# A two-layer selective-scan stage: ScalarE's 16 scalings split around two exponentials, the first spreads copied by GpSimd instead of DMA, odd pairs folded before even pairs

**Profiler page.** One profiled execution on the slowest core, in us unless ns is written; L12 is line 12 of the kernel. 1 busy time (PEld: TensorE's weight loads), 2 busy tenths in 40 slices (PEclk: granted clock), 3 DMA queues, 4 the chain that ended last, 5 costly groups with the idle time before them and its releaser, 6 DMA issues.

```text
span 796.5 us, 7580 instructions; the slowest of 8 cores (788.1 to 796.5 us)
## 1 busy us (share of the span) xinstructions
PE 596.8 (75%) x2623; PEld 311.2 (39%) x2623; DVE 548.1 (69%) x565; ACT 501.5 (63%) x897; POOL 353.1 (44%) x169
## 2 busy tenths in 40 slices
PE   7977548566576887755775674767898989889897
PEld 3443224232333134323342242322457844423454
DVE  1688579598689567866896886993355264598745
ACT  4687586578585176975756758742226564599952
POOL 0249558678577220965784785763114210000000
PEclk9887767868778699776877887777598989999999
DMA  9576424613532004653353362300000000000000
GB/s 263 170 175 145 107 57 107 154 54 106 131 80 53 0 1 115 144 148 69 80 134 90 92 150 64 95 11 0 0 1 1 1 1 1 0 1 1 2 1 8
DMA packets 15783, 55.99 MB, mean 70 GB/s; under 512 B 3040, under 2 KB 3424, under 8 KB 15488
## 3 DMA queue, kind: packets, MB, share of 16 engines
q1 hardware_dynamic: 15744, 55.50, 28.2%
HBM read 41.72 MB, written 1.18 MB: 54 GB/s over the span
## 4 chain that ended last, share of the span: by engine, by line
PE 42%; ACT 30%; DVE 14%; issue 9%; DMA 2%; POOL 1%; SPq 0%; DVEq 0%; ACTq 0%; POOLq 0%
ACT fourth L686 15%; PE P_y L1305 10%; DVE state L1013 8%; PE P_b L1391 7%; PE P_b L1305 3%; ACT P_m L713 3%; PE P_m L1305 2%; PE P_y L1629 2%; PE P_c L1305 2%; PE P_y L1316 2%; ACT delta L891 1%; ACT soft L891 1%; ACT spare L891 1%; ACT fourth L891 1%; POOL prod L524 1%
## 5 line engine op out<-in xcount | busy, mean ns | idle before, releaser
L686 ACT ACTIVATE fourth<-padded,b_turned 128x128 f32<-128x128 f32 x496 | 148.5, 389 | 57.1 <-PE P_b L1391 56.7
L1391 PE MATMUL P_m<-shared_weights,fourth 128*128 128x128 f32 x256 | 51.6, 367 | 123.3 <-DVE state L1013 115.0
L1013 DVE TENSOR_TENSOR_SCAN state<-P_m,fourth 128x1024 f32<-128x1024 f32 x32 | 73.2, 2288 | 85.0 <-ACT P_m L713 76.4
L524 POOL TENSOR_TENSOR prod<-prod,spare 128x1024 f32<-128x1024 f32 x44 | 102.8, 2357 | 28.9 <-DVE prod L1013 28.9
L1305 PE MATMUL P_y<-prod,shared_weights 128*64 128x512 f32 x288 | 97.2, 805 | 9.7 <-POOL prod L524 6.8
L1391 PEld LDWEIGHTS P_m<-shared_weights,fourth 128*128 128x128 f32 x256 | 41.1, 189 | 137.2 <-issue 130.2
L515 POOL TENSOR_TENSOR fourth<-soft,spare 128x1024 f32<-128x1024 f32 x21 | 49.6, 2364 | 66.9 <-DVE state L1013 45.8
L1013 DVE TENSOR_TENSOR_SCAN prod<-spare,P_m 128x1024 f32<-128x1024 f32 x32 | 72.9, 2278 | 3.1 <-PE P_m L1391 1.5
L1022 DVE TENSOR_TENSOR state<-state,P_c 128x1024 f32<-128x1024 f32 (+1 forms) x66 | 74.5, 1170 | 0.0
L1013 DVE TENSOR_TENSOR_SCAN prod<-spare,P_b 128x1024 f32<-128x1024 f32 x32 | 72.3, 2258 | 0.0
L1305 PE MATMUL P_y<-state,shared_weights 128*64 128x512 f32 x288 | 70.4, 606 | 0.0
(11 more groups left out here) (340 smaller groups left out, 1124.7 us busy)
## 6 DMA issues: line engine op xcount, KB each, us to landing
spare<-bc_store SPq DMA_DIRECT2D x86, 256.0 KB, 4.3
fourth<-bc_store SPq DMA_DIRECT2D x42, 256.0 KB, 4.2
soft<-soft SPq DMA_DIRECT2D x24, 256.0 KB, 4.9
lqhk<-delta SPq DMA_DIRECT2D x16, 256.0 KB, 5.0
shared_weights<-in_shared_w SPq DMA_DIRECT2D x1, 3892.0 KB, 24.8
delta<-delta SPq DMA_DIRECT2D x8, 256.0 KB, 6.2
entry_weights<-in_entry_w SPq DMA_DIRECT2D x2, 961.0 KB, 9.7
delta<-in_pick_w SPq DMA_DIRECT2D x1, 1024.0 KB, 11.2
```

What stands on the lines that cost most here:

```text
L524: last = nc.gpsimd.tensor_tensor(place(pair, dh), place(pair, dh), slots[load % 3], ALU.mult)
L686: last = nc.scalar.activation(turned_part(b, q), du_block(b), ACT.Identity, scale=b_turned[:, kk // 2, n:n + 1])
L1013: nc.vector.tensor_tensor_scan(place(pair, dh)[:, back], decay[:, back], drive[:, back], 0.0, ALU.mult, ALU.add).then_inc(scanned.sem, 1)
L1391: last = nc.tensor.transpose((P_m, P_b)[dh][:, b * 128:b * 128 + 128], turned_drive[:, dh, b * 128:b * 128 + 128], sw("ident"))
```

**Old kernel.**

| what | value |
|---|---|
| time, median of 3 runs | 796.57 us (795.75 to 825.15) |
| the profiled execution's own time | 798.34 us |
| its span, on the slowest core (core 5) | 796.5 us (the 8 cores 788.1 to 796.5) |
| busy in the span: PE, DVE, ACT, POOL | 596.8, 548.1, 501.5, 353.1 us |
| from 108 to 258 us (the later steps of layer 0): PE, DVE, ACT, POOL | 101.77, 125.20, 102.55, 110.78 us of 150 |
| granted TensorE clock in that stretch, as a share of full speed | 0.78 |
| a scan on VectorE, 128x1024, four groups of the page | 2288, 2278, 2258, 2265 ns each |
| two multiplications by C in one step on VectorE | 2.33 us |
| one scaling of 128x128 on ScalarE, mean | 389 ns (16 in a row take 4.79 us) |
| an exponential of 128x1024 on ScalarE | 1.10 to 1.14 us |
| a multiplication of 128x1024 on GpSimd | 2.36 us |
| share of the chain that ended last: PE, ACT, DVE | 42%, 30%, 14% |

**Computes.**

```python
def _selective_scan(u, delta, A, Bm, Cm, D):        # 4 directions k, 128 channels, 16 states n, 1024 steps l
    def step(h, inp):
        ut, dt, bt, ct = inp
        dA = jnp.exp(dt[..., None] * A)
        h = dA * h + dt[..., None] * bt[:, :, None, :] * ut[..., None]
        y = jnp.sum(h * ct[:, :, None, :], axis=-1)
        return (h, y)
...
    xs = jnp.stack([x_row, x_col, x_row[..., ::-1], x_col[..., ::-1]], axis=1)
    x_dbl = jnp.einsum('bkdl,kcd->bkcl', xs, x_proj_w)
    dts, Bs, Cs = jnp.split(x_dbl, [DT_RANK, DT_RANK + D_STATE], axis=2)
    dts = jnp.einsum('bkrl,kdr->bkdl', dts, dt_proj_w)
    delta = jax.nn.softplus(dts + dt_proj_b[None, :, :, None])
    out_y = _selective_scan(xs, delta, A, Bs, Cs, Ds.reshape(K, D_INNER))
```

**Change tried.** On ScalarE the 16 scalings for the next even pair are done in three parts: six, the exponential of the odd pair's first unit, four, its second exponential, six. At steps 0 and 4 and at the last step of a direction all 16 come after both exponentials; there the copy of the turned `du` stands between the exponentials. The copies of the column rows come before the first scalings of step 0, and `take_b(1)` at its end instead of at step 2. The first direction's spreads of `delta` and `du` are made by GpSimd copies, one after another, instead of six transfers in a queue; the small subtraction `second_part` goes from VectorE to GpSimd, with its source taken from `bc_rows`. TensorE folds the odd pair before the even one, turns `du` before the folds, does the last even fold of a layer after the four matmuls that prepare the join, and does up to two small matmuls with zero weights in each step (`hold_pace`).

The core of the diff:

```diff
+def sums_to(pair):
+    t, j = divmod(pair, PAIRS)
+    return t * UNITS + (2 * j if j % 2 and j + 1 < PAIRS else min(2 * j + 4, UNITS))
...
+        def spread(t, kk, dh, of_du=False):
+            if kk == 0:
+                low, high = (LOW_DU, HIGH_DU) if of_du else (LOW_STEP, HIGH_STEP)
+                return first_spread.sem, first_spread.at(t, high if dh else low)
+            low, high = (low_du, high_du) if of_du else (low_step, high_step)
+            return (high.sem, high.at(t, kk * 16)) if dh else (low.sem, low.at(t, kk * 32))
...
-                    sp.wait_ge(low_step.sem, low_step.at(t, (kk + 1) * 32))
+                    sp.wait_ge(*spread(t, kk, 0))
                     sp.dma_start(step_high[lower, kk, :], delta[upper, kk, :]).then_inc(high_step.sem, 16)
                 def upper_du(kk):
-                    sp.wait_ge(low_du.sem, low_du.at(t, (kk + 1) * 32))
+                    sp.wait_ge(*spread(t, kk, 0, of_du=True))
                     sp.wait_ge(du_mm.sem, du_mm.at(t, kk + 2))
                     sp.dma_start(du_high[lower, kk % 2, :], du_high[upper, kk % 2, :]).then_inc(high_du.sem, 16)
-                spread_steps(0)
-                spread_du(0)
                 store_rows(0)
-                upper_steps(0)
-                upper_du(0)
...
+                def second_part(c):
+                    rows = slice(32, 64)
+                    pool.wait_ge((part_row, part_col)[c].sem, t + 1)
+                    pool.wait_ge(bc_copied.sem, bc_copied.at(t, c + 1))
+                    nc.gpsimd.tensor_tensor(parts[rows, c, :], bc_rows[rows], parts[rows, c, :],
+                                            ALU.subtract).then_inc(part_two.sem, 1)
+                lower, upper = own
+                pool.wait_ge(delta_out.sem, delta_out.at(t, 2))
+                if t:
+                    pool.wait_ge(exp_out.sem, exp_out.at(t - 1))
+                for rows in own:
+                    last = nc.gpsimd.tensor_copy(step_low[rows, 0, :], delta[lower, 0, :])
+                last.then_inc(first_spread.sem, 1)
+                pool.wait_ge(first_spread.sem, first_spread.at(t, LOW_STEP))
+                pool.wait_ge(du_dve.sem, du_dve.at(t))
+                nc.gpsimd.tensor_copy(step_high[lower, 0, :], delta[upper, 0, :]).then_inc(first_spread.sem, 1)
+                for rows in own:
+                    last = nc.gpsimd.tensor_copy(du_low[rows, 0, :], du_high[lower, 0, :])
+                last.then_inc(first_spread.sem, 1)
+                pool.wait_ge(first_spread.sem, first_spread.at(t, LOW_DU))
+                pool.wait_ge(du_mm.sem, du_mm.at(t, 2))
+                nc.gpsimd.tensor_copy(du_high[lower, 0, :], du_high[upper, 0, :]).then_inc(first_spread.sem, 1)
+                pool.wait_ge(first_spread.sem, first_spread.at(t, HIGH_DU))
+                second_part(0)
+                pool.wait_ge(part_two.sem, part_two.at(t, 1))
                 drives(1)
+                pool.wait_ge(drive_out.sem, drive_out.at(t, 2))
+                second_part(1)
+                pool.wait_ge(part_two.sem, part_two.at(t))
...
-                    nc.scalar.copy(b_turned[:, c, :], P_c[:, 0:TB * 2 * NS]).then_inc(b_out.sem, 1)
-                def scale_du(pair, blocks):
-                    j = pair - t * PAIRS
-                    kk, m = divmod(j, MS)
-                    for b in blocks:
-                        for q in range(2):
-                            n = b * 2 * NS + NS * (kk % 2) + q * MS + m
-                            last = nc.scalar.activation(
-                                turned_part(b, q), du_block(b),
-                                ACT.Identity, scale=b_turned[:, kk // 2, n:n + 1])
-                    last.then_inc(scaled.sem, 1)
+                    nc.scalar.copy(b_turned[:, c, :], (P_y if c else P_c)[:, 0:TB * 2 * NS]).then_inc(b_out.sem, 1)
+                def scale_du(pair, a, z):
+                    kk, m = divmod(pair - t * PAIRS, MS)
+                    for i in range(a, z):
+                        b, q = divmod(i, 2)
+                        n = b * 2 * NS + NS * (kk % 2) + q * MS + m
+                        last = nc.scalar.activation(turned_part(b, q), du_block(b), ACT.Identity,
+                                                    scale=b_turned[:, kk // 2, n:n + 1])
+                    return last
...
-                    def next_drive():
-                        if m == MS - 2:
-                            act.wait_ge(du_mm.sem, du_mm.at(t, kk + 3))
-                            nc.scalar.copy(du_turned, image(P_c[:])).then_inc(du_act.sem, 1)
-                            act.wait_ge(du_act.sem, du_act.at(t, kk + 2))
+                    more, turns = j + 2 < PAIRS, m == MS - 2
+                    ahead = more and not turns and j not in (0, 4)
+                    if ahead:
                         act.wait_ge(drive_turned.sem, nth_unit(2 * (first + j) + 1))
-                        scale_du(first + j + 2, range(TB))
-                    if j and j + 2 < PAIRS:
-                        next_drive()
+                        scale_du(first + j + 2, 0, 6)
                     if j == 0:
                         take_step(1)
                     decay_of(j + 1, 0)
                     if j == 0:
                         take_step(2)
+                    if ahead:
+                        scale_du(first + j + 2, 6, 10)
+                    if more and turns:
+                        act.wait_ge(du_mm.sem, du_mm.at(t, kk + 3))
+                        nc.scalar.copy(du_turned, image(P_c[:])).then_inc(du_act.sem, 1)
                     decay_of(j + 1, 1)
                     if j == 0:
-                        next_drive()
-                    if j + 2 < PAIRS:
+                        act.wait_ge(proj_mm.sem, proj_mm.at(t))
+                        nc.scalar.copy(parts[0:64, 1, :], P_y[0:64]).then_inc(part_col.sem, 1)
+                        act.wait_ge(bc_written.sem, bc_written.at(t, 16))
+                        act.wait_ge(part_two.sem, part_two.at(t, 1))
+                        nc.scalar.copy(bc_rows[:], P_y[64:128]).then_inc(bc_copied.sem, 1)
+                    if more:
+                        if turns:
+                            act.wait_ge(du_act.sem, du_act.at(t, kk + 2))
+                        if not ahead:
+                            act.wait_ge(drive_turned.sem, nth_unit(2 * (first + j) + 1))
+                        scale_du(first + j + 2, 10 if ahead else 0, 2 * TB).then_inc(scaled.sem, 1)
                         decay_of(j + 2, 0)
                         decay_of(j + 2, 1)
                     if j == 0:
-                        act.wait_ge(proj_mm.sem, proj_mm.at(t))
-                        nc.scalar.copy(parts[0:64, 1, :], P_y[0:64]).then_inc(part_col.sem, 1)
-                        if t:
-                            act.wait_ge(bc_written.sem, bc_written.at(t - 1))
-                        nc.scalar.copy(bc_rows[0:64], P_y[64:128]).then_inc(bc_copied.sem, 1)
+                        take_b(1)
                     if j == 2:
                         softplus_rest()
-                        take_b(1)
...
-                    kk, m = divmod(pair - t * PAIRS, MS)
+                    j = pair - t * PAIRS
                     for dh in range(2):
                         last = half(P_y[dh * DH:dh * DH + DH], sw("fold"), place(pair, dh), halves[h],
-                                    start=m == 0 and kk in (0, 2), stop=m == MS - 1 and kk in (1, 3))
+                                    start=j in (1, 2 * MS + 1), stop=j in (2 * MS - 2, PAIRS - 1))
                         if h:
                             last.then_inc(summed.sem, 1)
+                def hold_pace():
+                    nc.tensor.matmul(P_y[0:DH, halves[1]], zeros[:], SW[:, 0:HALF], start=False, stop=False)
...
+                pe.wait_ge(part_two.sem, part_two.at(t, 1))
                 spread_c(first + 1)
+                pe.wait_ge(part_col.sem, part_col.at(t))
+                pe.wait_ge(bc_copied.sem, bc_copied.at(t))
+                project_turned(1, P_y)
                 for j in TURNED:
                     pair, (kk, m) = first + j, divmod(j, MS)
-                    if j + 2 < PAIRS:
-                        pe.wait_ge(scaled.sem, nth_pair(pair + 2))
-                        for dh in range(2):
-                            pe.wait_ge(scanned.sem, 2 * pair + dh + 3)
-                            turn_drive(pair + 2, dh)
+                    if j + 2 == PAIRS:
+                        break
+                    pe.wait_ge(scaled.sem, nth_pair(pair + 2))
+                    for dh in range(2):
+                        pe.wait_ge(scanned.sem, 2 * pair + dh + 3)
+                        turn_drive(pair + 2, dh)
+                        if dh == 0 and j not in (0, 2 * MS):
+                            hold_pace()
                     if j == 0:
-                        pe.wait_ge(part_two.sem, part_two.at(t))
```

(74 more changed lines are left out.)

**After the run.** Run time went down by 7.6%.

| | before | after |
|---|---|---|
| median of the runs, us | 796.96 (4 runs, 795.75 to 825.15) | 735.96 (4 runs, 734.91 to 738.02) |
| ratio to before, 95% interval | | 0.9242 [0.9211, 0.9274] |
| span of the slowest core, us | 796.5 | 733.0 |
| the other cores, us | 788.1 to 794.3 | 728.5 to 732.9 |

What follows compares the result with a forecast made beforehand. A loop through ScalarE, VectorE and TensorE sets the pace, no engine full. Gains of 27 us a layer, 54 for two, give 743 us, plus 3 allowed: 746 us, 728 to 770 at 8 in 10.

Steps and rivals of the forecast that it cites:

- The rival, TensorE's new order and clock: Experiments' rival, no chance given: with ScalarE's old order put back, plain steps stay below 11.4 us, time below 751 us.
- Turning steps: At the last step of a direction, exponentials come ahead of all scalings: 3 us back for each turn (9).
- Plain steps: With the scalings split, a step falls from 12.33 us to VectorE's 11.3; some ten a layer give 10 us.
- Step 4: Behind the softplus, where VectorE idles 7.78 us; exponentials go ahead of all the scalings, giving 5 us back.
- The layer's end: TensorE waits 3.37 us for GpSimd before the join's matmuls; those now fill that wait: 3 us.
- GpSimd's copies: First spreads become six GpSimd copies of about 1.0 us, replacing transfers; against a shorter transfer queue, nothing counted.
- Zero matmuls and handoffs: An allowance of 3 us for the whole kernel, taking the forecast from 743 to 746 us.
- The prediction's way to a slower kernel: GpSimd delays first products 10 us a layer, stretched transposes keep the loop at 12.4 us: 817 us; slower: 0.04.

**Why the prediction was right, and which of its terms were off.**

**The main cause.** The kernel became 61 us faster, 735.96 us for 796.96, because ScalarE no longer does all 16 scalings ahead of the odd pair's exponentials, so VectorE need not stand idle before the odd scan. Before, that wait summed to 76.4 us over the two layers; after, to 6.8. With the old order put back into the new kernel the time was 780.39 us, and the wait was 73.7 us again; with the new order alone in the old kernel it was 746.23 us in one run, and the wait 5.8 us. From either side the order is worth most of the change, 44 and 51 us of 61, though 13 of the 44 are plain steps that took longer than the old kernel's, with a zero matmul between the two banks' transposes.

**The rival, TensorE's new order and clock.** If the new order of the folds, the earlier turns of `du` and the zero matmuls brought the gain, a kernel that keeps them would keep it. The new kernel with ScalarE's old order keeps them all, and was only 17 us faster than the old one; the old kernel with ScalarE's new order has none of them, and was 51 us faster. The folds do add something: with ScalarE's order alone the odd scan still waited 12.9 us in all for the fold of the odd pair before it, and with odd pairs folded first that wait is 2.0 us.

**The time.** 746 us was forecast, in 728 to 770, and 736 measured. The mechanism held, a loop through ScalarE, VectorE and TensorE that becomes VectorE's own work; a plain step fell from 12.36 to 10.98 us. The forecast had 11.3 for it, the sum of the lengths of VectorE's rows; but each row starts some 0.08 us before the one ahead of it has ended (scans of 2.26 to 2.29 us start 2.17 to 2.20 us apart). Several terms were mis-sized, and that the sum came within 10 us is partly luck, as their errors cancelled:

- *Turning steps (the last step of a direction), 9 us a layer forecast.* The three gave 16.0 us in layer 0, 5.3 each, where 3 was forecast. ScalarE's order alone, in the old kernel, gave 3.4 each. The forecast left out that the copy of the turned `du` comes off the path: before, TensorE's folds of 3.58 us stood in the chain ahead of the turn of `du`, and now it is turned ahead of them. With ScalarE's old order in the new kernel a turning step took 14.9 to 15.0 us in layer 0, for 17.8 to 18.1 before. The new idle time behind each was 1.40 us at two of the three, for 2 to 3 forecast.
- *Plain steps, 10 us forecast for ten.* Nine gave 7.0 us and step 2 gave 1.3, because the steps behind turning ones took up to 13.32 us. The zero matmuls did that: without them those steps were 11.1 to 11.5 us.
- *Step 4, 5 us forecast.* 4.9 us, but the size is right in part by luck. The forecast had it from the exponentials going ahead of the scalings. In the new kernel with ScalarE's old order step 4 took 14.52 us, for 18.87 before and 13.99 after, so the other parts of the change give 4.35 us without it. By the traces that is the earlier copy of the turned column rows of B, for which ScalarE had been idle 5.30 us; the forecast does not mention it. ScalarE's order alone, in the old kernel, gave 3.5.
- *The layer's end, 3 us forecast.* 7.8 us. The forecast had the four joins fill TensorE's wait for GpSimd. With ScalarE's order alone, and the joins where they were, the end already fell from 21.12 to 15.26 us: the wait ahead of the fold was 0.89 us in place of 3.37, and the joins halved, from 8.0 to 4.2 us. Over the joins the granted clock was 0.50 before, and 1.00 in that run, in the kernel after, and without the zero matmuls. Of TensorE's two levels, 1.2 and 2.4 GHz, they were at the lower one before, behind 3.37 us of idle time and a fold of 3.68 us, and at the higher one after.
- *GpSimd's copies, nothing forecast.* They delayed the first scan by 4.55 us in layer 0 and 3.87 in layer 1. The copies themselves took 1.04 to 1.32 us each, near the 1.0 forecast; the loss is on VectorE, whose eight small scalings beside them took 5.31 us in place of 1.66. With the transfers back, and GpSimd nearly done before the scalings, they took 1.77 us and the kernel 730.61, so the net price was 5.4 us. In the kernel after two of the eight are stretched beside copies, to 1059 and 1057 ns, and one beside the subtraction, to 2362, where 282 is the median: by that some 1.6 us come from the copies and 2.1 from the subtraction. No run moved one of the two without the other. The prediction's way to a slower kernel had GpSimd delay the first products by 10 us a layer and the loop stay at 12.4 us; the delay came at under half of that size, and the loop did not stay.
- *Zero matmuls and handoffs, 3 us forecast.* The zero matmuls alone cost 14.4 us: without them the kernel took 721.55 us. Behind a turning step, where the granted clock was 0.53, one of them takes 1.97 us and delays the second bank's transposes by as much; VectorE's second scan of the step then waited 1.51 us for these. Some 9.9 us of it are in the six steps behind turning ones; the rest of the two layers' 13.6 us lies in pieces of under 1 us each.

Did the clock pay for the zero matmuls? Over the later steps of layer 0 it was granted at 0.79 with them and at 0.82 without (0.78 to 0.82 over the eight cores with them, 0.82 to 0.86 without), and a plain step with no idle time on VectorE was 10.98 us either way. The Trainium skill's page "TensorE: Matmul & The Clock Gate" (What's actually happening) says that activity releases the throttle; by that rule alone the zero matmuls would help, and in this pair of runs the granted clock did not rise with them.

**What to carry to other kernels.**

When two engines hand one buffer back and forth and neither is full, look for work in the queue that nobody waits for yet, standing ahead of work that another engine waits for: here cutting 4.79 us of scalings into three pieces around two exponentials filled VectorE without making any instruction shorter. Work put in to keep an engine's clock up belongs where nothing is waiting behind it, and deserves a run without it, because here it cost 14.4 us of a gain that would have been 75. When small copies move to an idle engine, read what the engine beside it does in the same microseconds; its rows, not the copies' own, showed most of the price.

**What the runs showed of the hardware that was not expected.**

VectorE's 128x128 scalings slow down beside GpSimd. In the kernel before, with GpSimd idle beside them, one took 278 to 289 ns. In the kernel after three of the first eight took 1059, 1057 and 2362 ns: they start during two of GpSimd's copies and its subtraction (2.39 us), and each ends 0.09 us after that instruction of GpSimd has ended, while the five others took 274 to 287. So each looks held until the whole instruction beside it is over. The spread for the kernel after is in this row, in which the durations are the shortest, the median and the longest:

```profile
L1031 DVE TENSOR_SCALAR fourth<-padded,b_turned x16: 274/282/2362, 42.3 to 283.4; 128x128 f32<-128x128 f32 x16
```

The Trainium skill's "GPSIMD Engine Reference" (8. Key points) says that GpSimd shares its SBUF interfaces with VectorE, with contention for some kinds of VectorE instruction; these rows agree, 5.31 us against 1.66 to 1.77. VectorE's scans, 2.26 to 2.29 us each, show no such stretch beside GpSimd's multiplications.
